# Vision-transformer layer on one core: the order of the CLS work, of the last stores, and the size of the first loads

**Profile.** One profiled execution on the slowest core, in us unless ns is written; L12 is line 12 of the kernel. 1 busy time (PEld: TensorE's weight loads), 2 busy tenths in 40 slices (PEclk: granted clock), 3 DMA queues, 4 the chain that ended last, 5 costly groups with the idle time before them and its releaser, 6 DMA issues.

```text
span 100.9 us, 3295 instructions
## 1 busy us (share of the span) xinstructions
PE 92.4 (92%) x1233; PEld 80.0 (79%) x1233; DVE 76.5 (76%) x280; ACT 53.3 (53%) x168; POOL 36.5 (36%) x77
## 2 busy tenths in 40 slices
PE   5788999999959999999999999999989799799980
PEld 4476998998949699889889998988977488488840
DVE  5617448768988898888898889787998886789540
ACT  3202460931275539457826846594681859578420
POOL 5704089333854505522370444227022004800000
PEclk9999999999999999999999999999999999999999
DMA  2999430041013000400220050000000000000052
GB/s 38 354 360 332 123 140 6 0 110 56 0 34 122 10 3 0 156 6 0 58 104 0 3 156 6 0 0 6 0 0 10 0 0 6 0 3 0 28 198 97
DMA packets 2609, 6.37 MB, mean 63 GB/s; under 512 B 305, under 2 KB 1089, under 8 KB 2593
## 3 DMA queue, kind: packets, MB, share of 16 engines
q1 hardware_dynamic: 2272, 5.76, 17.7%
q10 hardware_dynamic: 320, 0.41, 1.2%
HBM read 5.36 MB, written 0.80 MB: 61 GB/s over the span
## 4 chain that ended last, share of the span: by engine, by line
PE 68%; DVE 12%; DMA 5%; issue 4%; POOL 4%; ACT 3%; SPq 1%; POOLq 0%; DVEq 0%; ACTq 0%
PE t_ps L573 10%; PE k_ps L588 6%; PE k_ps L486 5%; DMA pa<-pack_a 5%; PE s_ps L633 5%; PE s_ps L621 4%; PE o_ps L486 4%; PE q_ps L486 4%; PE o_ps L646 4%; PE o_ps L481 3%; DVE s_max L1022 3%; PE s_ps L607 2%; POOL ln_s L388 2%; PE q_ps L682 2%; PE s_ps L813 2%
## 5 line engine op out<-in xcount | busy, mean ns | idle before, releaser
L388 POOL TENSOR_TENSOR ln_s<-ln_s,powers 128x2 f32<-128x2 f32 x8 | 5.7, 716 | 24.8 <-DVE ln_s L951 24.8
L573 PE MATMUL t_ps<-wt,xt_next 128*128 128x192 f32 x72 | 12.9, 326 | 0.0
L573 PEld LDWEIGHTS t_ps<-wt,xt_next 128*128 128x128 f32 x72 | 11.5, 190 | 0.0
L1361 ACT ACTIVATE probs<-s_sub 128x260 f32<-128x260 f32 (+1 forms) x17 | 8.5, 509 | 3.6 <-DVE s_sub L1028 3.4
L388 POOL TENSOR_TENSOR ln_rstd<-ln_rstd,powers 128x1 f32<-128x1 f32 x8 | 4.5, 560 | 12.8 <-DVE ln_rstd L1064 12.8
L1028 DVE TENSOR_TENSOR s_sub<-s_ps,s_max 128x260 f32<-128x260 f32 (+1 forms) x17 | 8.7, 530 | 0.1
L1022 DVE TENSOR_REDUCE s_max<-s_ps 128x12 f32<-128x780 f32 x8 | 7.7, 967 | 0.7 <-PE s_ps L621 0.7
L1374 ACT ACTIVATE probs_t<-s_ps 128x512 f32<-128x512 f32 (+2 forms) x14 | 6.9, 493 | 1.1 <-PE s_ps L633 1.0
L588 PE MATMUL k_ps<-pb,ln_t 96*64 96x96 f32 x128 | 7.0, 252 | 0.4 <-ACT k_heads L1351 0.4
L633 PE MATMUL s_ps<-ident,probs 128*128 128x128 f32 x48 | 6.9, 278 | 0.4 <-ACT probs L1361 0.4
L588 PEld LDWEIGHTS k_ps<-pb,ln_t 96*64 96x64 f32 x128 | 5.5, 136 | 1.9 <-issue 1.3
(11 more groups left out here) (276 smaller groups left out, 235.2 us busy)
## 6 DMA issues: line engine op xcount, KB each, us to landing
xt_next<-xt SPq DMA_DIRECT2D x7, 384.0 KB, 3.0
pc<-pack_c SPq DMA_DIRECT2D x1, 769.0 KB, 8.2
wt<-wtok SPq DMA_DIRECT2D x2, 288.0 KB, 4.6
pb<-pack_b SPq DMA_DIRECT2D x1, 432.0 KB, 7.0
xt_first<-xt ACTq DMA_DIRECT2D x2, 192.0 KB, 4.8
out_tok<-h_all SPq DMA_DIRECT2D x1, 384.0 KB, 2.4
out_tok<-h_all SPq DMA_DIRECT2D x2, 192.0 KB, 2.9
pa<-pack_a SPq DMA_DIRECT2D x1, 194.5 KB, 5.3
```

The costliest lines, as they stand in the source:

```text
L388: pool.tensor_tensor(dst, src, exponents, ALU.pow).then_inc(step, 1)
L573: last = mm(bank[:, 0:D], x[:, c, :], wt[:, c, :], start=c == 0, stop=c == PC - 1)
L1361: act.activation(probs[p % 2][:, r].rearrange("p r m j -> p (r m j)"), s_sub[:, r].rearrange("p r h j -> p (r h j)"), ACT.Exp, scale=SM_SC ...
```

**Timings so far.**

| what | value |
|---|---|
| time, median of 3 runs | 101.97 us (101.61 to 102.56) |
| profiled execution: its time | 102.6 us |
| its span in the trace | 100.9 us |
| PE busy | 92.4 us (92%) |
| DVE busy | 76.5 us (76%) |
| ACT busy | 53.3 us (53%) |
| POOL busy | 36.5 us (36%) |
| granted TensorE clock | 1.0 (2.4 GHz level) |

**Reference program.**

```python
h = einsum('bnd,de->bne', patches, W) + b                 # 16 x 64 x 768 -> 192
h = concatenate([cls_tok for each image, h], axis=1)      # 65 tokens
x = layernorm(h)                                          # attention, 12 heads of 16, causal
h = h + softmax(mask(q k^T / 4)) v @ Wo + bo
x = layernorm(h); Xn = x / (norm(x) + 1e-6)               # soft MoE, 8 experts x 4 slots
logits = Xn @ slot_directions
D = softmax(logits, over tokens); C = softmax(logits, over slots)
Y = C @ (gelu(D^T Xn @ W_down + b_down) @ W_up + b_up)
out = h + Y
```

**Change tried.** Four things. The CLS chain: its turned value goes ahead of the queries and keys of pair 1, and its projection ahead of the embedding of pair 2, on TensorE; VectorE and GpSimd take the attention row, the residuals and the norm of the CLS token earlier; `largest_scores(1)` goes ahead of `spread_values(1)`. One chunk, not two, of the embedding of pair 3 runs ahead of `projection(0)`. The first pixels and the embedding weights come in three parts of two chunks, not two of three, and 13 dummy matmuls, not 15, run ahead. At the end, the CLS output of groups 0 to 2 goes ahead of the tokens of pairs 4 to 7 and that of group 3 behind them; the last token store moves from SyncE to ScalarE and the CLS store from ScalarE to SyncE.

```diff
-        WAIT_INPUTS, WAIT_NORM2 = 15, 14
-        FIRST_CHUNKS, AHEAD_CHUNKS = 4, 2
+        WAIT_INPUTS, WAIT_NORM2 = 13, 14
+        FIRST_CHUNKS, AHEAD_CHUNKS = 4, 1
...
-        PC_PARTS = [slice(0, PC // 2), slice(PC // 2, PC)]
+        PC_PARTS = [slice(i * PC // 3, (i + 1) * PC // 3) for i in range(3)]
...
         # SyncE, after the stores of pairs 0 to 3 and 4, 5
-            sp.wait_ge(y_ready, 6)
-            sp.wait_ge(y_act, 2)
-            sp.dma_start(out_tok[:, 6:8, :], h_all[:, 6:8, :]).then_inc(out_sp, 16)
+            sp.wait_ge(yc_ready, 1)
+            sp.dma_start(out_cls, cls_out[:, :]).then_inc(out_sp, 16)
...
         # GpSimd
             pack_weights()
-            norm1_power(2)
             cls_residual()
             residual(0)
+            residual(1)
             power(c2_s[:, 2:4], c2_s[:, 0:2], powers[:, 1:3], cls_step, CLS["norm2_3"])
-            residual(1)
+            norm1_power(2)
+            cls_norm2()
             residual(2)
-            cls_norm2()
...
         # TensorE
             scores(0)
+            cls_turned(cls_vb, "v_turned")
             queries_and_keys(1)
-            cls_turned(cls_vb, "v_turned")
+            cls_projection()
             embedding(2, t_ps)
             turn_probs(0)
-            cls_projection()
             values(1)
...
-            cls_outputs(0)
+            for c in range(GROUPS - 1):
+                cls_outputs(c)
             for p in range(4, PAIRS):
                 token_outputs(p)
-            for c in range(1, GROUPS):
-                cls_outputs(c)
+            cls_outputs(GROUPS - 1)
...
         # VectorE
             def slot(t):
-                largest_scores(t)
-                if t == 1:
-                    cls_norm2()
+                if t > 1:
+                    largest_scores(t)
                 residual_and_mean(t - 1, o_ps)
...
             subtract_largest(0, 1)
+            cls_output()
             slot_directions()
+            cls_statistics2()
             norm1_statistics(2, t_ps)
-            cls_output()
+            cls_norm2()
             norm1(2)
             normalise_context(0, o_ps)
-            cls_statistics2()
+            largest_scores(1)
             spread_values(1)
...
         # ScalarE
             turned_norm1(1, o_ps)
+            cls_turned(cls_v_t, "v_t")
             queries(1)
             exponentials(0, 0)
             keys(1)
-            cls_turned(cls_v_t, "v_t")
...
-            act.wait_ge(yc_ready, 1)
-            act.dma_start(out_cls, cls_out[:, :]).then_inc(out_act, 16)
+            act.wait_ge(y_ready, 6)
+            act.wait_ge(y_act, 2)
+            act.dma_start(out_tok[:, 6:8, :], h_all[:, 6:8, :]).then_inc(out_act, 16)
```

More of the change, by code:

```diff
@@ L214, in vit_tower_kernel @@
         cls_v_done = sem("cls_v_done")
-        in_first, in_wt = [sem("in_first_0"), sem("in_first_1")], [sem("in_wt_0"), sem("in_wt_1")]
+        in_first, in_wt = [[sem(f"{n}_{i}") for i in range(3)] for n in ("in_first", "in_wt")]
         const_a, idle_ready, ones_ready, zeros_ready = (
```

**Effect.** The kernel now needs 1.6% more time.

| | before | after |
|---|---|---|
| time, median | 102.25 us (101.61 to 102.94, 6 runs) | 104.29 us (103.35 to 105.23, 6 runs) |
| ratio | | 1.0155, 95% interval 1.0117 to 1.0192 |
| profiled execution: time and span | 102.6 us, 100.9 us | 103.35 us, 101.6 us |

What follows compares the result with a forecast made beforehand. TensorE was taken to set the pace for most of the span, with gains only where it waits and at the ends. Middle -0.75, start +0.1 and end +0.05 were summed to -0.6 us: 101.4 us, range 100.8 to 102.1.

Steps and rivals of the forecast that it cites:

- The start: Start of the kernel: first embedding ends earlier, but VectorE takes the residual only at 7.80; no gain, 0 to 0.2 us lost.
- sized by the constants alone: Start: a third load issue ahead of the packed constants, landed at 7.04 before, should delay them little; 0 to 0.2 us.
- The middle: Stretch before pair 0's normed row is turned at 30.13: earlier CLS work on VectorE wins about 0.75 us of TensorE's wait.
- wait of 1.03 us before pair 0's second norm: TensorE's wait before 30.13: VectorE's CLS statistics (0.74 us) and factor (about 0.35 us) leave this stretch, some 1.1 us.
- pair 2's norm now reaches VectorE just when the context of pair 0 does, and I take 0.2 us off for it: Middle: pair 2's embedding ends some 0.65 us later behind the CLS projection; its norm's meeting pair 0's context costs 0.2 us.
- The gain of 0.75 us: Middle: some 1.1 us of CLS work removed, 0.2 us taken off for pair 2's norm; about 0.75 of 1.03 us won.
- The end: Last outputs: tokens 0.75 us later, last token store's issue shortened by perhaps 0.6 to 0.9 us; about cancelling, +0.05 us.
- one term misread: End: the last token store's slow issue of 1.30 us on SyncE is shortened on its own queue, by perhaps 0.6 to 0.9 us.
- What is full stays won or lost: After the middle: TensorE is full behind the gap, so the about 0.75 us won there should stay won until the end.
- The prediction's way to the slower side: Constants land 0.4 us later, CLS store ends the kernel 0.6 us later, pair 2's norm eats the middle's gain: 102.7 us.

**Why the prediction was wrong, step by step.**

The forecast was 101.4 us, 0.6 us less than before. Measured were 104.29 us against 102.25, ratio 1.0155 (1.0117 to 1.0192). **The main cause is the start: two dummy matmuls fewer ahead of the first embedding, and the first loads in thirds.** (Thirds are three parts of two chunks, where the kernel before has halves, two parts of three.) The whole change with the start alone taken back runs at 1.0024 (0.9992 to 1.0056), the whole change beside it at 1.0114 (1.0066 to 1.0162), so the start costs 0.9% there, and 1.3% by the first measurement of the change. Taking two dummies out of the kernel before, with nothing else changed, costs 1.75% (1.26 to 2.23). With the loads in thirds but 15 dummies the changed kernel runs at 1.0068 (1.0031 to 1.0106), between the two; how the start's loss divides between dummies and thirds is therefore not clear of noise.

**The start, forecast at 0 to +0.2 us: missed, and this is the step that failed most.** It had two faults.
- The two dummies were not in the sum at all, though they are what TensorE runs ahead of its first embedding. With two dummies less and halves, the trace shows all twelve matmuls of the first embedding at 527 ns and more where they took 326, the embedding 4.18 us long instead of 2.42, VectorE waiting 1.92 us for it, and the queries of pair 0 1.09 us later.
- The thirds were sized by the constants alone, and those landed where forecast (7.06 against 7.04). What moved was behind them: the third issue puts the issue of pair 1's pixels from 2.17 to 2.65 us, and they were there at 9.21 in the first trace of the change, 9.69 in the second and 8.67 with 15 dummies, against 8.45 in the trace of before. TensorE stood 1.55, 0.99 and 0.71 us for them. The middle values of the runs differ by 0.44% (1.0068 less 1.0024), or 0.45 us, but their intervals overlap. With 13 dummies in the kernel before, thirds even measured less than halves (1.0132 against 1.0175, timed apart and with overlapping intervals). The landings scatter by more than that between executions (8.16 us in one trace of the start alone), so the size of this part stays open.

**How the dummies cost their time is not shown.** The record of the full clock (2.4 GHz) begins at 3.92, 3.92, 4.18, 6.74 and 7.14 us in five traces with 15 dummies; a sixth shows it nowhere in its first embedding, 4.18 us long like that with 13. With 13 dummies it begins at 5.00, 5.45, 6.10 and 9.13. So in no trace with 13 was the full clock there before 5 us, and in three of six with 15 it was by 4.2. But these are few, and where it rose at 3.92 the fourteenth dummy had begun only 0.03 to 0.04 us before, so that the two dummies in question can hardly have brought it. Nor do the traces order the starts: the queries of pair 0 begin at 11.03, 11.33, 11.43, 11.48, 11.76 and 13.05 us with 15 dummies, at 10.86, 11.87, 12.41 and 12.52 with 13. A later rise of the clock is the likeliest way, but only the one trace shows it; neither trace of the change itself has it as the limit, for in both the start is bound by the pixels of pair 1 and the full clock has come by 5.5 us. The Trainium skill, page "TensorE: Matmul & The Clock Gate", Part 1, says that the array's default is the throttled state and that activity releases it. The traces agree: nearly all dummies take 417 to 421 ns, and in the kernel before the last two take 297 and 273 ns as the full clock comes at 3.92.

A second way is open for the 1.75%. In the trace of the kernel with two dummies less, 1.0 us of the 2.1 us lost is not at the start but in the last store, which landed after 3.2 us instead of 1.6. With the start alone changed, all of the trace's loss is there. How often this happens in the untraced runs is not known. In the five traces with the changed end it did not happen, and with that end the start still costs 0.9%.

**The middle, forecast at -0.75 us: wrong in sign, +0.36 us.** The wait of 1.03 us before pair 0's second norm did go, as forecast: from the turned context of pair 0 to the turn of its second norm the changed kernel takes 5.00 us, not 5.83, a gain of 0.83. What failed is the step "pair 2's norm now reaches VectorE just when the context of pair 0 does, and I take 0.2 us off for it". That context is turned 14.06 us after the queries of pair 0, not 12.87: 1.19 us were to be taken off, not 0.2. VectorE idled 0.68 us for the CLS projection, then took 1.29 us, not 0.49, for the four slot-direction multiplies that run beside GpSimd's residual additions, and came to pair 2's residual about 1.1 us after the embedding's end. The context of pair 0 was finished behind all of it, and TensorE waited 1.12 us there: the old wait, moved 4 us ahead. (The gain of 0.75 us does not follow from its own terms either; 1.1 less 0.2 is 0.9.) The stretch from the queries of pair 0 to the turn of its second norm is 18.69 to 18.70 us in four traces without this part of the change and 19.05 to 19.06 in five with it. With TensorE's and ScalarE's order changed but VectorE's and GpSimd's left, it is 18.89: the context comes only 0.19 us later, and nothing is gained behind it. The Trainium skill, page "SBUF — State Buffer", section "Who interferes with whom", says that a VectorE instruction with two inputs in SBUF contends with a GpSimd instruction that reads SBUF, and one of them blocks. The 1.29 us beside the additions and the 0.49 us without them agree; no run moved the additions alone.

**The end, forecast at +0.05 us: right within the noise, with one term misread.** The changed end alone runs at 1.0011 (0.9964 to 1.0058), and in the traces the stretch from the last slot outputs on is 5.86 us, against 5.92. The last token outputs of TensorE end 0.65 us later behind the CLS groups, forecast at 0.75, and the last token store's issue takes 0.36 us, not 1.30. But the 1.30 us were no fixed price of SyncE's queue: with the end as before, that issue took 1.30 and 1.23 us in two traces and 0.38 in the other three, where the CLS store was slow in its place.

**What is full stays won or lost.** From the turn of pair 0's second norm to the last slot outputs all ten traces take 64.8 us. That part held, and so the losses of the first 31 us reached the end undiminished.

The middle values of the runs, in shares of 102.25 us, are: middle and end +0.24%, thirds +0.44%, dummies +0.46 to 0.87%; of these only thirds and dummies together are clear of noise. The prediction's way to the slower side, given as 102.7 us, has terms that add up to 103.0 (0.4 and 0.6 us on 101.97, with the middle's gain gone); the dummies are not among them.

**What to carry to other kernels.**

Dummy matmuls ahead of the first load are not free to trim: two fewer cost 1.75% in the kernel before. A change of their number is to be priced by what the first real matmuls take at either clock (4.18 and 2.42 us for twelve here) and then measured in many executions, since the same start shows both. When loads are split, follow the last transfer behind the added issue, not only the first one. When a chain is moved forward on one engine to close a late wait, add up that engine's queue from the new place on, with its waits for other engines and with what now runs beside it; the wait may only change its place.

**What the runs showed of the hardware that was not expected.**

A small store landed late where it met a 16 KB instruction fetch. In the trace of the kernel before, the last of these fetches ran from 97.18 to 98.40 us and the CLS store's sixteen packets of 768 B from 99.24 to 99.63. With the start alone changed, the fetch ran from 98.54, the moment when the last token store's packets ended, to 99.84, and the CLS store's packets from 98.65 to 99.94: fifteen of the sixteen had begun by 98.82, and the last began at 99.83, when the fetch was all but over. The same store of 12 KB, first in the kernel before and then there, where the last figure is its time to landing:

```profile
out_cls<-cls_out ACTq DMA_DIRECT2D x1, 12.0 KB, 1.6
```

```profile
out_cls<-cls_out ACTq DMA_DIRECT2D x1, 12.0 KB, 3.1
```

It showed in three of the five traces that have the end as before (3.1, 3.2 and 3.2 us), each time with the fetch between the token stores and the CLS store, and it added 1.0 us from the end of `cls_out` to the end of the span (3.5 to 3.6 us instead of 2.5 to 2.6). In the other two the fetch ran beside the issue of the last token store, which took 1.30 and 1.23 us there and 0.38 in the three. In four of the five traces with the changed end the fetch was over at most 0.2 us before or 0.1 us after the first packets of the last stores, in the fifth it came after the span, and that stretch is 2.4 to 2.6 us in all five. Which of the two happens was not brought under control here, so that the fetch is the cause is read from the order of the packets alone. The Trainium skill, page "Runtime: NRT & Kernel Launch", section "Instruction fetch mechanics", says that each engine's sequencer fetches its program in blocks of 16 KiB through a DMA queue of its own and that this is mostly hidden; the packets' size agrees, and in these three traces it was not hidden, if the fetch is the cause.

Between executions the first loads scatter widely: the constants were there between 6.2 and about 8.1 us, and the pixels of pair 1 between 7.9 and 9.7. The middle stretch agrees to 0.01 us in traces of the same order, so that it is in the start and at the last stores that the traced executions differ.
